# Six centred banks in the feed-forward norm, and an unrolled two-bank norm behind the state-space layers

### What does this kernel compute?

```python
h = h * jax.lax.rsqrt(jnp.mean(h * h, axis=-1, keepdims=True) + eps) * w      # behind the state-space layers
...
def layer_norm(x, g, b):                                                      # eps 1e-5
    m = jnp.mean(x, axis=-1, keepdims=True)
    v = jnp.mean(jnp.square(x - m), axis=-1, keepdims=True)
    return (x - m) * jax.lax.rsqrt(v + EPS) * g + b
...
h = layer_norm(x, g3, b3)                                                     # (16, 256, 128)
a, bgate = jnp.split(h @ w_ff + b_ff, 2, axis=-1)                             # 512 and 512 features
x = (a * jax.nn.gelu(bgate, approximate=False)) @ w_out + b_out + x
```

### What was edited?

In the feed-forward norm the centred blocks go to six banks instead of four (the two of the first gate projections are added), the squares to three buffers instead of two, and ScalarE squares two blocks ahead instead of one. TensorE centres six blocks first, and then takes the mean square of block `m` ahead of centring block `m + 6`. The waits that guard the shared banks at the start of the up and the down projections are changed to match.

The norm behind the state-space layers is unrolled. It gets three buffers of squares, two each of logarithm and inverse root, two PSUM banks, and squares two blocks ahead.

```diff
--- before.py
+++ after.py
@@ -1284,14 +1284,15 @@
         with ExitStack() as ctx:
             def sb(name, shape, dt):
                 return ctx.enter_context(nc.sbuf_tensor(f"{name}_f{index}", shape, dt))
-            sqx = [sb(f"sqx{i}", [P, C2], F32) for i in range(2)]
+            sqx = [sb(f"sqx{i}", [P, C2], F32) for i in range(3)]
             lnv = [sb(f"lnv{i}", [P, C2], F32) for i in range(2)]
             rstd = [sb(f"rstd{i}", [P, C2], F32) for i in range(2)]
             hn0 = [sb(f"hn0{i}", [P, C2], F32) for i in range(2)]
             hn = sb("hn", [P, BLOCKS, C2], F32)
             gl = [sb(f"gl{i}", [P, C2], F32) for i in range(2)]
             ff = [sb(f"ff{c}", [P, C2], F32) for c in range(NC)]
-            XC, VAR = [ps(0), ps(1), ps(4), ps(5)], [ps(2), ps(3)]
+            XC, VAR = [ps(0), ps(1), ps(4), ps(5), ps(6), ps(7)], [ps(2), ps(3)]
+            NX = len(XC)
             OUT = [ps(0), ps(1)]
             A, G = [ps(4), ps(5)], [ps(6), ps(7)]
 
@@ -1318,13 +1319,13 @@
                 @block.tensor
                 def _(pe):
                     def centred(m):
-                        after(pe, s["hn0"], n0 + m - 3, m < 4)
-                        pe.matmul(two(XC[m % 4][:]), self.centre[:], x_block(m), start=True, stop=True).then_inc(s["xc_mm"], 1)
+                        after(pe, s["hn0"], n0 + m - NX + 1, m < NX)
+                        pe.matmul(two(XC[m % NX][:]), self.centre[:], x_block(m), start=True, stop=True).then_inc(s["xc_mm"], 1)
 
                     def var(m):
                         pe.wait_ge(s["sqx"], n0 + m + 1)
                         after(pe, s["lnv"], n0 + m - 1, m < 2)
-                        pe.matmul(VAR[m % 2][:], self.ones_mean[:], sqx[m % 2][:], start=True, stop=True).then_inc(s["var_mm"], 1)
+                        pe.matmul(VAR[m % 2][:], self.ones_mean[:], sqx[m % 3][:], start=True, stop=True).then_inc(s["var_mm"], 1)
 
                     def up(i):
                         m, c = i // NC, i % NC
@@ -1332,26 +1333,28 @@
                             pe.wait_ge(s["hn"], n0 + m + 1)
                         after(pe, s["act"], n0 * NC + i - 1, i < 2)
                         if i < 2:
-                            pe.wait_ge(s["hn0"], n0 + BLOCKS - 1 + i)
+                            pe.wait_ge(s["hn0"], n0 + NX - 1 + i)
                         pe.matmul(A[c % 2][:], w["up"][:, c * P:(c + 1) * P], hn[:, m, :], start=True, stop=True)
                         pe.matmul(G[c % 2][:], w["up"][:, FF + c * P:FF + (c + 1) * P], hn[:, m, :],
                                   start=True, stop=True).then_inc(s["up_mm"], 1)
 
                     def down(i):
                         m, c = i // NC, i % NC
-                        if c == 0:
-                            after(pe, s["res"], n0 + m - 1, m < 2)
+                        if c == 0 and m < 2:
+                            pe.wait_ge(s["hn0"], n0 + NX + m + 1)
+                        elif c == 0:
+                            pe.wait_ge(s["res"], n0 + m - 1)
                         pe.wait_ge(s["act"], n0 * NC + i + 1)
                         pe.matmul(OUT[m % 2][:], w["down"][:, c, :], ff[c][:], start=(c == 0),
                                   stop=(c == NC - 1)).then_inc(s["out_mm"], 1)
 
                     pe.wait_ge(w["sem"], w["count"])
-                    for m in range(3):
+                    for m in range(NX):
                         centred(m)
                     for m in range(BLOCKS):
-                        if m + 3 < BLOCKS:
-                            centred(m + 3)
                         var(m)
+                        if m + NX < BLOCKS:
+                            centred(m + NX)
                     for i in range(BLOCKS * NC):
                         up(i)
                         if i >= 2:
@@ -1365,8 +1368,8 @@
 
                     def square(m):
                         act.wait_ge(s["xc_mm"], n0 + m + 1)
-                        after(act, s["var_mm"], n0 + m - 1, m < 2)
-                        a(sqx[m % 2][:], XC[m % 4][:], ACT.Square).then_inc(s["sqx"], 1)
+                        after(act, s["var_mm"], n0 + m - 2, m < 3)
+                        a(sqx[m % 3][:], XC[m % NX][:], ACT.Square).then_inc(s["sqx"], 1)
 
                     def rsqrt(m):
                         act.wait_ge(s["var_mm"], n0 + m + 1)
@@ -1376,10 +1379,11 @@
                         a(rstd[m % 2][:], lnv[m % 2][:], ACT.Exp, scale=-0.5).then_inc(s["rstd"], 1)
 
                     nc.scalar.preload_act_table_set("natural_log_exp_and_others")
-                    square(0)
+                    for m in range(2):
+                        square(m)
                     for m in range(BLOCKS):
-                        if m + 1 < BLOCKS:
-                            square(m + 1)
+                        if m + 2 < BLOCKS:
+                            square(m + 2)
                         rsqrt(m)
                     nc.scalar.preload_act_table_set("gelu_and_others")
                     act.wait_ge(w["sem"], w["count"])
@@ -1396,7 +1400,7 @@
 
                     def scaled(m):
                         dve.wait_ge(s["rstd"], n0 + m + 1)
-                        v.scalar_tensor_tensor(hn0[m % 2][:], XC[m % 4][:], vecs[:, 0:1], rstd[m % 2][:],
+                        v.scalar_tensor_tensor(hn0[m % 2][:], XC[m % NX][:], vecs[:, 0:1], rstd[m % 2][:],
                                                ALU.mult, ALU.mult).then_inc(s["hn0"], 1)
 
                     def shifted(m):
@@ -1473,47 +1477,54 @@
 def final_norm(nc, sb, ps, sem, hT, weight, vec_sem, ones_mean, eps):
 
     s = {k: sem("n_" + k) for k in ("sq", "ms_mm", "lnv", "rstd", "x")}
-    sq = sb("sq_n", [P, 2, SEQ], F32)
-    lnv = sb("lnv_n", [P, 2, SEQ], F32)
-    rstd = sb("rstd_n", [P, 2, SEQ], F32)
-    MS = ps(0)
+    BLOCKS = NB // 2
+    sq = [sb(f"sq_n{i}", [P, 2, SEQ], F32) for i in range(3)]
+    lnv = [sb(f"lnv_n{i}", [P, 2, SEQ], F32) for i in range(2)]
+    rstd = [sb(f"rstd_n{i}", [P, 2, SEQ], F32) for i in range(2)]
+    MS = [ps(i) for i in range(2)]
+
+    def x_block(m):
+        return hT[:, m * 2:m * 2 + 2, CTX:]
+
+    def two(ap):
+        return ap.rearrange("p (a b) -> p a b", a=2)
+
     with nc.Block() as block:
-        def steps(eng, step):
-            step(0)
-            with eng.Fori(1, NB // 2) as m:
-                step(m)
-
         @block.tensor
         def _(pe):
-            def step(m):
+            for m in range(BLOCKS):
                 pe.wait_ge(s["sq"], m + 1)
-                pe.wait_ge(s["lnv"], m)
-                pe.matmul(MS[:], ones_mean[:], sq[:].rearrange("p a b -> p (a b)"),
-                          start=True, stop=True).then_inc(s["ms_mm"], 1)
-            steps(pe, step)
+                if m >= 2:
+                    pe.wait_ge(s["lnv"], m - 1)
+                pe.matmul(two(MS[m % 2]), ones_mean[:], sq[m % 3][:], start=True, stop=True).then_inc(s["ms_mm"], 1)
 
         @block.scalar
         def _(act):
-            def step(m):
-                act.wait_ge(s["ms_mm"], m)
-                nc.scalar.activation(sq[:], hT[:, bass.ds(m * 2, 2), CTX:], ACT.Square).then_inc(s["sq"], 1)
+            def square(m):
+                if m >= 3:
+                    act.wait_ge(s["ms_mm"], m - 2)
+                nc.scalar.activation(sq[m % 3][:], x_block(m), ACT.Square).then_inc(s["sq"], 1)
+
+            nc.scalar.preload_act_table_set("natural_log_exp_and_others")
+            for m in range(2):
+                square(m)
+            for m in range(BLOCKS):
+                if m + 2 < BLOCKS:
+                    square(m + 2)
                 act.wait_ge(s["ms_mm"], m + 1)
-                nc.scalar.activation(lnv[:].rearrange("p a b -> p (a b)"), MS[:], ACT.Ln, bias=eps[:, 0:1]).then_inc(s["lnv"], 1)
+                nc.scalar.activation(lnv[m % 2][:], two(MS[m % 2]), ACT.Ln, bias=eps[:, 0:1]).then_inc(s["lnv"], 1)
                 act.wait_ge(s["lnv"], m + 1)
-                act.wait_ge(s["x"], m)
-                nc.scalar.activation(rstd[:], lnv[:], ACT.Exp, scale=-0.5).then_inc(s["rstd"], 1)
-            nc.scalar.preload_act_table_set("natural_log_exp_and_others")
-            steps(act, step)
+                if m >= 2:
+                    act.wait_ge(s["x"], m - 1)
+                nc.scalar.activation(rstd[m % 2][:], lnv[m % 2][:], ACT.Exp, scale=-0.5).then_inc(s["rstd"], 1)
 
         @block.vector
         def _(dve):
-            def step(m):
+            dve.wait_ge(vec_sem, 16)
+            for m in range(BLOCKS):
                 dve.wait_ge(s["rstd"], m + 1)
-                x = hT[:, bass.ds(m * 2, 2), CTX:]
-                nc.vector.scalar_tensor_tensor(x, x, weight, rstd[:], ALU.mult, ALU.mult).then_inc(s["x"], 1)
-            dve.wait_ge(vec_sem, 16)
-            steps(dve, step)
-
+                x = x_block(m)
+                nc.vector.scalar_tensor_tensor(x, x, weight, rstd[m % 2][:], ALU.mult, ALU.mult).then_inc(s["x"], 1)
 
 
 NVEC = 11
```

### Where does the old version spend its time?

One profiled execution on the slowest core, in us unless ns is written; L12 is line 12 of the kernel. 1 busy time (PEld: TensorE's weight loads), 2 busy tenths in 40 slices (PEclk: granted clock), 3 DMA queues, 4 the chain that ended last, 5 costly groups with the idle time before them and its releaser, 6 DMA issues. The chain is left out here.

```text
span 4987.1 us, 64084 instructions
## 1 busy us (share of the span) xinstructions
PE 4330.3 (87%) x18792; PEld 2720.4 (55%) x18792; DVE 3601.4 (72%) x4593; ACT 3104.4 (62%) x7020; POOL 2957.4 (59%) x2190
## 2 busy tenths in 40 slices
PE   6888888888888888777776989999999899999998
PEld 3444444444444444555553656666666366666663
DVE  4988889898988999988885655555555355555563
ACT  5666666666666666667664546666655366666553
POOL 4888888888888888888884334344423033444330
PEclk8999999999999999999987999999999999999999
DMA  4333334333333333333331000000000000000000
GB/s 148 133 124 129 125 128 136 127 128 128 128 135 128 128 129 132 132 134 133 133 133 59 1 15 1 1 1 0 1 7 17 15 1 0 0 0 0 7 0 17
DMA packets 88465, 360.94 MB, mean 72 GB/s; under 512 B 11425, under 2 KB 18497, under 8 KB 88225
## 3 DMA queue, kind: packets, MB, share of 16 engines
q1 hardware_dynamic: 88224, 358.23, 20.2%
HBM read 353.47 MB, written 4.72 MB: 72 GB/s over the span
## 5 line engine op out<-in xcount | busy, mean ns | idle before, releaser
L242 PE MATMUL banks<-st,ident 128*128 128x320 f32 (+1 forms) x4096 | 1347.8, 462 | 476.3 <-DVE st L475 385.7
L551 POOL TENSOR_TENSOR dbu<-dtx,Bb 128x640 f32<-128x640 f32 x1024 | 1555.5, 1548 | 0.1
L242 PEld LDWEIGHTS banks<-st,ident 128*128 128x128 f32 x4096 | 800.2, 205 | 948.7 <-DVE st L475 556.8
L384 ACT ACTIVATE banks<-dt,aneg 128x320 f32<-128x320 f32 x2048 | 999.7, 521 | 461.0 <-DVE st L475 432.1
L467 DVE TENSOR_TENSOR_SCAN banks<-banks,dbu 128x641 f32<-128x641 f32 x768 | 1143.7, 1489 | 196.4 <-ACT banks L384 164.0
L1255 POOL TENSOR_TENSOR pb_s<-pb_s,rc_s 128x512 f32<-128x512 f32 x512 | 522.1, 1041 | 787.5 <-DVE rc_s L1212 787.5
L1206 DVE TENSOR_REDUCE nmx_s<-banks 128x2 f32<-128x512 f32 x512 | 329.9, 686 | 530.2 <-PE banks L1034 530.2
L475 DVE TENSOR_TENSOR st<-banks,Cb 128x640 f32<-128x640 f32 (+1 forms) x768 | 606.6, 790 | 57.9 <-DVE banks L467 0.5
L1149 ACT ACTIVATE pb_s<-banks,nmx_s 128x256 f32<-128x256 f32 x1024 | 471.7, 473 | 249.5 <-DVE nmx_s L1206 249.3
L559 POOL TENSOR_TENSOR st<-st,Cb 128x640 f32<-128x640 f32 (+1 forms) x256 | 377.1, 1473 | 266.6 <-DVE st L467 265.9
L939 POOL TENSOR_TENSOR pb_x<-pb_x,rc_x 128x1024 f32<-128x1024 f32 x96 | 182.7, 1903 | 375.2 <-DVE rc_x L886 375.2
(11 more groups left out here) (146 smaller groups left out, 6399.5 us busy)
## 6 DMA issues: line engine op xcount, KB each, us to landing
Bb<-scratch SPq DMA_DIRECT2D x256, 640.0 KB, 3.8
Cb<-scratch SPq DMA_DIRECT2D x256, 640.0 KB, 3.8
scratch<-bcf SPq DMA_DIRECT2D x64, 40.0 KB, 3.4
hT<-in_xT SPq DMA_DIRECT2D x1, 2048.0 KB, 8.9
cwb<-in_cw SPq DMA_DIRECT2D x8, 256.0 KB
out_xT<-hT SPq DMA_DIRECT2D x8, 256.0 KB, 2.1
wi<-in_wi SPq DMA_DIRECT2D x4, 256.0 KB
weights<-in_L_qT SPq DMA_DIRECT2D x1, 512.0 KB, 3.9
```

Of the source, the lines that this page charges most:

```text
L242: mm = pe.matmul(PY[:, h, used(n):TOK], ident[:], STH[i % RING][:, h, used(n):TOK], start=False, stop=(i == NS - 1))
L384: e = a(DAH[i % 2][:, h, :TOK], dt[n % 2][:, h, :], ACT.Exp, scale=aneg[layer(n) % 2][:, h, i:i + 1])
L551: gp.tensor_tensor(DBUH[i % RING][:, :, :TOK], dtx[n % 2][:], bcast(Bb[i // CHUNK][:, i % CHUNK, :], 1, HALF), ALU.mult).then_inc(s["dbu"], 1)
```

### What were the times without the change?

| | |
|---|---|
| time, median of 3 executions | 4989.89 us (4987.56 to 4990.7) |
| profiled execution: time, span | 4988.88 us, 4987.1 us |
| mean granted TensorE clock | 0.942 of full |
| TensorE / VectorE / ScalarE / GpSimd busy | 87% / 72% / 62% / 59% of the span |
| norm behind the state-space layers, first square to last scaling | 2692.39 to 2725.68 us |
| first feed-forward stage, first centring to first GELU | 3857.74 to 3892.11 us |
| second feed-forward stage, first centring to first GELU | 4868.29 to 4902.85 us |
| end of the second feed-forward stage | end of the span |

### What was expected?

Chains of waits in three norms that run alone were taken as the bound: 17 us plus 12 us off 4989.9 gives 4961. With an allowance for the clock it predicted 4962 us, 8 times in 10 between 4955 and 4971.

### What happened to the run time?

Change in run time: -0.62%.

| | before | after |
|---|---|---|
| time, median | 4990.03 us (4985.39 to 4994.23, 6 runs) | 4958.7 us (4956.3 to 4960.95, 6 runs) |
| ratio after/before | | 0.9938, 95% interval 0.9925 to 0.9951 |
| profiled execution: time, span | 4988.88 us, 4987.1 us | 4956.3 us, 4954.4 us |
| norm behind the state-space layers, first square to last scaling | 33.3 us | 16.2 us |
| first feed-forward stage, first centring to first GELU | 34.4 us | 27.7 us |

The kernel became 31.3 us faster. The three norms lost 17.1, 6.7 and 9.5 us, 33.3 us together; the spans of the two profiled executions differ by 32.7 us, and the medians by 31.3.

The account below looks back on a forecast made before the run.

Parts of the forecast that it names:

- The norms run alone, so what they lose the kernel loses: All three changed places are norms that run alone; their savings, 17 + 12 = 29 us, come off the kernel's time.
- The norm behind the state-space layers: a serial chain of 4.03 us a block becomes ScalarE's pace, 17 us saved: Norm behind the state-space layers: seven blocks save 2.30 us each, 16 us, and the last two 1 us more.
- Feed-forward: four turns become two, for a first mean square 1.7 us later: Feed-forward norm: two turns of some 5.6 us become 1.73 each, saving 7.8 us; four more first passes give 1.7 back.
- Feed-forward: 6 us in each stage: Both feed-forward stages: 7.8 us saved less 1.7 us given back leaves 6 us in each, 12 in two.
- The clock may take a few us of the gain: First projections after the feed-forward norm: may still run at the low clock as the norm ends sooner; a few us allowed.
- The way to the other side: Projections, both stages: twelve of 32 steps take twice as long at low clock, adding 62 us, 5023 us; slower 0.02.

### Why was the prediction right, and where a size was off?

The kernel went from 4990.03 to 4958.7 us (ratio 0.9938, 0.9925 to 0.9951); forecast were 4962 us, between 4955 and 4971. The main cause of the 31 us is that three norms, in which no other work runs, were held by chains of waits and not by any engine's work, and that the change opens these chains in part: 17.1 us in the norm behind the state-space layers, 6.7 and 9.5 us in the two feed-forward norms, by the traces. Forecast were 17, 6 and 6 us, and 1 us of loss to the clock.

- **The norms run alone, so what they lose the kernel loses.** Right. The projections behind the feed-forward norms took 81.7 us from the first GELU to the end of the stage, before and after. With the feed-forward part alone the kernel took 4974.62 us against 4988.22, with the other part alone 4974.58; the product of the two ratios, 0.9937, is that of the whole within their intervals.
- **The norm behind the state-space layers: a serial chain of 4.03 us a block becomes ScalarE's pace, 17 us saved.** Right: 33.3 us became 16.2, and a block takes 1.76 us, where 1.73 was forecast. Unrolling alone, with one buffer and one bank, kept 4.04 us a block and the kernel at 4989.02 us against 4988.22, so the loop was no part of it. With the squares two blocks ahead and one bank a block took 2.91 us at a granted clock of 0.50. With the second bank it took 1.78 us at that clock and 1.76 us at the higher one, so the bank brought the rest.
- **Feed-forward: four turns become two, for a first mean square 1.7 us later.** Right in mechanism. A turn is the time from one logarithm to the next while a centring waits. TensorE takes its matmuls in program order, and a mean square whose input is ready stands behind a centring that waits for VectorE to free a bank. The first centrings took 5.39 us in place of 3.67, the 1.7 us forecast (its 0.43 us a pass is the step from one start to the next; 3.67 us over eight passes would be 0.46). Six banks leave two such places. That it is the place and not the bank showed when TensorE's order alone was changed, with four banks: 4959.17 us against 4988.22, and 20.8 us to the first GELU in both stages, against 34.4 and 34.6. Some 5 of the 13.7 us in each stage are the clock's by an estimate from turns at either clock (four of 4.25 us in place of 22 us); the order alone was edited, and the rest is its own. The Trainium skill, "PSUM — Partial Sum Buffer", section "Engine vs sequencer instructions", says that matmuls start and complete in program order. The traces agree: no mean square started ahead of a waiting centring, through idle times of 2.2 to 2.3 us, and moving it in the program was what freed it.
- **Feed-forward: 6 us in each stage.** The term that was mis-sized: 6.7 and 9.5 us, 16.2 in place of 12. The sum took the two turns that go away at 5.6 us, close to the 5.5 us that they took on average (the four of before 22.0 and 22.2 us), and left those that stay as they were. In the second stage those that stay shrank too, to 4.3 and 4.2 us, 2.6 us together, for the clock was granted in full up to the GELU (1.00, against 0.75 before), where the first stage had 0.88 and turns of 5.9 and 5.1 us. Both stages also gained 0.9 us behind the last turn, which the sum left out. The first projections' inputs and banks are ready earlier, so the first GELU no longer waits 0.36 us for TensorE; and the squares two blocks ahead are worth 0.5 to 0.6 us, as the changed kernel with squares one block ahead showed (28.2 and 25.7 us to the first GELU, against 27.7 and 25.1).
- **The clock may take a few us of the gain.** Wrong in sign: none of the first projections ran at the low clock (1.00 from 3866 to 3872 us and from 4866 to 4872 us), and the clock gave the 2.6 us of the second feed-forward norm. Behind the state-space layers it rose too (0.82 against 0.50), but there ScalarE sets the pace, and that gave next to nothing. The forecast lay 3.3 us above the measured time: 1 us was this loss that did not come, and 4.2 us the two feed-forward norms, while the medians differ by 2 us less than the three norms lost in the traces. So the number came closer than its terms did, and that part is luck.
- **The way to the other side**, projections at the low clock for a dozen steps, did not occur: the granted clock was 1.00 from 3872 to 3948 us and from 4873 to 4946 us, with TensorE busy throughout.

Not settled: why the clock fell in the first feed-forward norm and not in the second, with the same instructions, and how much of the gain would remain if the clock were the same before and after; no run was made for either.

### What carries over to other kernels?

Where an engine works in program order, read its list for an instruction whose wait is late and which has a ready one of the critical chain behind it. Moving the ready one ahead cost no memory here and brought 29 us; two more banks and a third buffer of squares, which only put off the same wait, brought 14 us. Both figures hold a part that is the clock's, which rose as the waits went: some 5 us of 13.7 in each stage in the first case, by estimate, and 2.6 us in one stage of the second. In a serial chain over small blocks count how many buffers each link needs: the squares ahead took 4.03 us a block to 2.91, the second bank took it to 1.76, and the unrolled code by itself took nothing off.

### What did the runs show of the hardware that was not expected?

- The same feed-forward norm took 27.7 us in the first stage and 25.1 us in the second, and did so again in the kernel with only that part of the change (27.7 and 25.1 us) and with squares one block ahead (28.2 and 25.7 us): the clock was 0.88 in the one and 1.00 in the other each time, in one profiled execution of each kernel. With the order alone changed it fell in neither, and both took 20.8 us. With the norm behind the state-space layers alone changed, the untouched feed-forward norms took 33.7 and 33.5 us at a clock of 0.80, against 34.4 and 34.6 us at 0.75.
- The switch of ScalarE's table ahead of the GELU cost its load and nothing that can be seen behind it. In the changed kernel the last exponential of the second stage starts at 4868.28 us and takes 0.63, and the timeline goes on:

```profile
4868.93 1.28 ACT L1388 ACT_TABLE_LOAD   x1
...
4870.22 1.27 ACT L1394 ACTIVATE gl_f<-banks,vecs 128x512 f32<-128x512 f32 x2
```

The GELU starts 1.31 us after the end of the exponential. The Trainium skill, "ScalarE: Activation LUTs", section "What ACT_TABLE_LOAD costs", gives about 1283 ns for the load, which agrees with 1.28 us, and 1380 ns more for a drain, which this trace does not show.
